# One core, all engines: instruction orders and PSUM banks of a Mamba, attention and ternary FFN layer laid out anew

## What was changed

The helper functions stay, and so do the calculations. New are the order of the calls in the lists of ScalarE, TensorE, GpSimd and VectorE, the table of PSUM banks, and the waits between TensorE's calls that follow from both. Calls of one kind stand together more often: three channel blocks of a chunk, or up to four sequences. ScalarE's list loads its two tables 15 times instead of 21 (eight and seven instead of eleven and ten). The diff, cut to its core:

```diff
-T_BANKS = ((0, 1), (4, 5), (7, 3), (5, 1), (7, 1), (7, 0), (1, 1), (4, 5))
+T_BANKS = ((0, 1), (6, 7), (1, 7), (3, 6), (2, 3), (2, 5), (3, 4), (0, 6))
-XP_BANKS = (2, 1, 7, 7, 4, 5, 5, 6)
+XP_BANKS = (0, 0, 3, 0, 0, 7, 5, 4)
...
 # ScalarE
             silu_gate_in(0, 1)
+            first_tap(1, 2)
+            silu_gate_in(0, 2)
+            silu_input(0, 1)
+            silu_input(0, 2)
+            silu_input(1, 0)
             scale(2)
-            first_tap(1, 1)
-            silu_input(0, 1)
-            silu_gate_in(0, 2)
-            silu_input(0, 2)
-            first_tap(1, 2)
...
             take_v(1, 1)
             square_scores(4)
             square_scores(5)
+            square_scores(6)
+            square_scores(7)
             take_sums(4)
-            square_scores(6)
+            take_sums(5)
+            take_sums(6)
+            take_sums(7)
...
 # TensorE
             turn_in(0, 0)
             turn_in(0, 1)
-            pe.wait_ge(xt_ready, 2)
+            project_in(0, 1)
             project_in(0, 0)
-            project_in(0, 1)
...
 # GpSimd
             add_first(0, 0)
+            add_first(0, 1)
+            add_first(0, 2)
+            gate(0, 0)
+            gate(0, 1)
+            gate(0, 2)
             rest(1, 2)
             step_times_input(1, 0)
             step_times_input(1, 1)
-            add_first(0, 1)
-            add_first(0, 2)
-            gate(0, 0)
             step_times_input(1, 2)
-            gate(0, 1)
-            gate(0, 2)
             rest(2, 0)
+            rest(2, 1)
+            rest(2, 2)
+            step_times_input(2, 0)
+            step_times_input(2, 1)
+            step_times_input(2, 2)
...
 # VectorE
             largest_shortfall(0)
+            error(1, 0)
             memoryless_states(0, 0)
-            input_times_b(0, 1)
+            raise_flag(0)
+            error(1, 1)
+            skip(0, 0)
+            memoryless_states(0, 1)
+            memoryless_states(0, 2)
+            skip(0, 1)
             scan_first(0, 0)
-            skip(0, 0)
-            error(1, 0)
+            scan_first(0, 1)
             times_c(0, 0)
```

More of the change, by code:

```diff
@@ L59 @@
[L59 to L68, removed]
@@ L644, in _ @@
[L644 to L647, removed]
+            magnitude(2, 0)
+            exponential(2, 0)
+            positive_part(2, 0)
+            one_plus(2, 0)
+            positive_part(2, 1)
+            magnitude(2, 1)
+            exponential(2, 1)
+            one_plus(2, 1)
+            decays(1, 0)
+            decays(1, 1)
             magnitude(2, 2)
-            exponential(2, 1)
-            positive_part(2, 1)
@@ L878, in _ @@
+            take_input(3)
+            take_attention(6)
             silu_gate(0)
-            take_sums(6)
+            silu_gate(1)
+            square_hidden(0)
+            silu_gate(2)
+            silu_gate(3)
+            square_hidden(1)
+            take_q(2, 0)
+            square_hidden(2)
+            take_q(2, 1)
+            take_attention(7)
             take_k(2, 0)
-            square_hidden(0)
-            take_input(1)
-            take_q(2, 0)
             take_k(2, 1)
-            silu_gate(1)
@@ L953, in _ @@
-            take_input(10)
-            take_attention(15)
-            square_hidden(9)
-            silu_gate(10)
+            silu_gate(9)
+            take_input(10)
+            take_input(11)
+            silu_gate(10)
+            square_hidden(8)
+            silu_gate(11)
+            square_hidden(9)
+            take_hidden(3)
             take_hidden(4)
-            take_input(11)
-            silu_gate(11)
+            take_hidden(5)
+            take_hidden(6)
+            square_hidden(10)
@@ L1270, in _ @@
+            project_x(1)
+            pe.wait_ge(bc_ready, 2)
+            pe.wait_ge(conv[0], 9)
+            pe.wait_ge(conv[2], 9)
+            pe.wait_ge(dbl_ready, 2)
+            project_steps(1)
+            pe.wait_ge(delta_ready, 1)
+            spread_b(0)
+            pe.wait_ge(delta_ready, 3)
+            spread_cg(0)
+            pe.wait_ge(conv[1], 9)
             count_short(0)
             pe.wait_ge(bx_ready, 3)
+            turn_in(3, 0)
+            pe.wait_ge(flag_ready, 1)
@@ L1281, in _ @@
+            project_x(2)
+            pe.wait_ge(delta_ready, 4)
+            pe.wait_ge(p_done, 3)
+            pe.wait_ge(sz_ready, 9)
+            project_steps(2)
+            pe.wait_ge(delta_ready, 5)
+            project_out(0, 0)
+            pe.wait_ge(conv[0], 12)
+            project_out(0, 1)
+            pe.wait_ge(conv[1], 12)
             spread_b(1)
-            project_rest(3, 0)
-            pe.wait_ge(sz_ready, 9)
-            pe.wait_ge(p_done, 3)
+            pe.wait_ge(bc_ready, 3)
@@ new lines, in _ @@
+            values(2)
+            pe.wait_ge(bx_ready, 24)
+            scores(3)
+            pe.wait_ge(flag_ready, 8)
+            project_out(6, 0)
+            pe.wait_ge(nm_out, 2)
+            turn_sums(0)
+            pe.wait_ge(sq_ready, 10)
+            turn_sums(1)
+            pe.wait_ge(t_ready, 24)
+            values(3)
+            project_in(7, 2)
+            project_rest(7, 2)
+            states_pe(7)
+            pe.wait_ge(attn_ready, 1)
+            project_out(6, 1)
+            pe.wait_ge(attn_ready, 2)
@@ L1515, in _ @@
-            pe.wait_ge(attn_ready, 3)
+            turn_x(1)
+            pe.wait_ge(nm_out, 4)
+            project(0)
+            pe.wait_ge(p_done, 24)
+            project(1)
+            turn_sums(2)
+            turn_sums(3)
             pe.wait_ge(x_out, 4)
             project_qk(1, 0)
+            pe.wait_ge(attn_ready, 4)
+            project_qk(1, 1)
+            pe.wait_ge(h_added, 13)
+            turn_attention(2)
             pe.wait_ge(h_added, 14)
-            pe.wait_ge(nm_out, 4)
@@ new lines, in _ @@
+            values(6)
+            project_out(7, 0)
+            values(7)
+            turn_sums(4)
+            turn_sums(5)
+            project_out(7, 1)
+            turn_attention(4)
+            turn_attention(5)
+            pe.wait_ge(h_added, 15)
+            turn_sums(6)
+            turn_sums(7)
+            turn_input(0)
+            turn_x(2)
+            pe.wait_ge(att_out, 5)
+            project(4)
+            pe.wait_ge(att_out, 6)
+            turn_input(1)
+            pe.wait_ge(attn_ready, 7)
@@ L1576, in _ @@
-            pe.wait_ge(k_out, 6)
-            turn_attention(5)
-            pe.wait_ge(qxt_ready, 2)
-            pe.wait_ge(attn_ready, 6)
-            scores(7)
-            pe.wait_ge(y_done, 2)
-            pe.wait_ge(sg_ready, 2)
+            turn_attention(6)
+            pe.wait_ge(h_att, 5)
+            project(5)
+            pe.wait_ge(qxt_ready, 3)
+            project_up(2, 1)
+            pe.wait_ge(qxt_ready, 4)
+            project_up(2, 0)
+            pe.wait_ge(att_out, 7)
+            project_up(3, 1)
@@ L1671, in _ @@
-            project_up(5, 0)
+            pe.wait_ge(yt_ready, 2)
+            project(11)
             pe.wait_ge(v_out, 8)
-            turn_hidden(1)
-            turn_attention(11)
-            pe.wait_ge(attn_ready, 12)
-            project(10)
-            pe.wait_ge(y_done, 6)
-            turn_input(6)
+            pe.wait_ge(yt_ready, 3)
+            scores(13)
+            pe.wait_ge(h_att, 12)
+            pe.wait_ge(sq_ready, 38)
+            scores(14)
             pe.wait_ge(sq_ready, 39)
@@ L1739, in _ @@
-            pe.wait_ge(sg_ready, 9)
+            turn_attention(14)
+            turn_input(8)
+            pe.wait_ge(y_done, 8)
+            turn_input(9)
+            pe.wait_ge(attn_ready, 16)
+            turn_attention(15)
+            pe.wait_ge(h_att, 13)
+            turn_input(10)
+            pe.wait_ge(h_att, 14)
+            project_down(2)
+            pe.wait_ge(qxt_ready, 9)
+            project(14)
+            pe.wait_ge(qxt_ready, 10)
+            project(15)
+            project_up(8, 1)
@@ L1765, in _ @@
+            project_up(10, 1)
+            pe.wait_ge(sg_ready, 10)
+            project_up(10, 0)
+            project_up(11, 1)
+            turn_hidden(5)
+            pe.wait_ge(y_done, 9)
+            turn_hidden(6)
+            pe.wait_ge(y_done, 10)
+            project_up(11, 0)
+            pe.wait_ge(sg_ready, 11)
+            project_down(3)
             pe.wait_ge(sg_ready, 12)
+            project_down(4)
+            pe.wait_ge(y_done, 11)
             turn_input(12)
-            pe.wait_ge(h_att, 16)
@@ L2601, in _ @@
+            convolve(5, 0, 1)
+            states_dve(3)
+            convolve(5, 0, 2)
             error(4, 2)
-            states_dve(3)
             convolve(5, 2, 1)
+            delta(4, 1)
+            convolve(5, 0, 3)
             convolve(5, 2, 2)
+            convolve(5, 2, 3)
             delta(4, 2)
+            convolve(6, 0, 1)
+            convolve(6, 0, 2)
             input_times_b(4, 0)
-            convolve(5, 2, 3)
```

(168 more changed lines are left out.)

1812 lines of the change are left out of this document (756 added, 1056 removed).

## The computation

```python
x = emb[ids]                                    # 16 x 128 x 192
for i in range(2):                              # Mamba block, inner width 384, 16 states
    xr, res = split(rmsnorm(x) @ in_proj)       # 192 -> 2 * 384
    xr = silu(causal_conv4(xr) + conv_b)
    dt, B, C = split(xr @ x_proj)
    delta = softplus(dt @ dt_proj + dt_b)
    h = scan(exp(delta * A), delta * B * xr)    # along the 128 tokens
    x = x + ((h . C) + xr * D) * silu(res) @ out_proj
q, k, v = layernorm(x) @ w_qkv                  # 12 heads of 16
a = relu(1 + qk + qk**2 / 2); a = a / sum(a)
x = x + (a @ v) @ w_proj + b_proj
up, gate = bitlinear(layernorm(x), w_in)        # activations to 8 bits, weights to -1, 0, 1
x = x + bitlinear(silu(gate) * up, w_out)       # hidden width 512
```

## The kernel as it stood

| | before |
|---|---|
| median of three runs | 373.78 us (373.08 to 373.88) |
| profiled execution | span 368.3 us, 6291 instructions |
| PE busy | 298.6 us (81%) |
| DVE busy | 301.1 us (82%) |
| ACT busy | 286.5 us (78%) |
| POOL busy | 201.6 us (55%) |
| chain of waits, by engine | PE 33%, DVE 20%, issue 17%, POOL 15%, ACT 13% |

### Profiler output for the unedited kernel

The page is one execution under the profiler, slowest core; times in us unless marked ns, Lnnn a source line. Parts: engine busy times, 40 slices in busy tenths (PEclk is TensorE's granted clock), DMA queues, the critical chain, the costliest instruction groups (busy, mean ns, idle before and its releaser), DMA issues.

```text
span 368.3 us, 6291 instructions
## 1 busy us (share of the span) xinstructions
PE 298.6 (81%) x1714; PEld 167.9 (46%) x1714; DVE 301.1 (82%) x772; ACT 286.5 (78%) x596; POOL 201.6 (55%) x190
## 2 busy tenths in 40 slices
PE   0099966995688897886879689899999999998784
PEld 0144422323246362325553337574856774666443
DVE  3037899979979999999899997973557598899997
ACT  2349999867799889899995989865657996897663
POOL 6753035983586955747978739546103334247460
PEclk9999995799999999998999999999999999999869
DMA  6993000000000000000000000000000000000012
GB/s 156 112 285 86 1 2 0 0 3 0 0 2 1 1 2 0 2 0 2 1 0 4 0 0 4 3 0 2 1 3 2 2 1 2 13 13 21 12 36 84
DMA packets 7135, 7.88 MB, mean 21 GB/s; under 512 B 1643, under 2 KB 6138, under 8 KB 7098
## 3 DMA queue, kind: packets, MB, share of 16 engines
q1 hardware_dynamic: 5464, 5.71, 5.2%
q0 software_dynamic: 768, 1.57, 3.3%
q10 hardware_dynamic: 866, 0.17, 0.2%
HBM read 5.87 MB, written 1.57 MB: 20 GB/s over the span
## 4 chain that ended last, share of the span: by engine, by line
PE 33%; DVE 20%; issue 17%; POOL 15%; ACT 13%; DMA 1%; DVEq 0%; ACTq 0%; POOLq 0%
PE bank L1014 5%; POOL du L1871 4%; POOL pair L1877 3%; DVE arena L2210 3%; PE bank L1146 3%; PE bank L1115 3%; PE bank L1195 3%; PE bank L1159 3%; POOL arena L1865 3%; PE bank L1020 2%; PE bank L1181 2%; POOL arena L1883 2%; DVE arena L2223 2%; PE bank L1118 2%; DVE pair L2180 2%
## 5 line engine op out<-in xcount | busy, mean ns | idle before, releaser
L1014 PE MATMUL bank<-ring,win 128*128 128x512 f32 x96 | 51.9, 676 | 17.4 <-ACT ring L384 5.6
L2180 DVE SCALAR_TENSOR_TENSOR pair<-bank,cw,pair 128x504 f32<-128x504 f32 (+2 forms) x72 | 51.1, 737 | 9.5 <-ACT pair L337 7.2
L1883 POOL TENSOR_TENSOR arena<-arena 128x512 f32<-128x512 f32 x24 | 37.0, 1546 | 31.7 <-DVE arena L2223 19.2
L1865 POOL TENSOR_TENSOR arena<-arena,dl 128x512 f32<-128x512 f32 x24 | 32.6, 1364 | 36.1 <-DVE dl L2172 34.3
L1096 PE MATMUL bank<-wout,pair 128*128 128x192 f32 x192 | 37.7, 353 | 7.5 <-DVE arena L2204 2.6
L1096 PEld LDWEIGHTS bank<-wout,pair 128*128 128x128 f32 x192 | 34.0, 205 | 13.2 <-issue 4.7
L1014 PEld LDWEIGHTS bank<-ring,win 128*128 128x128 f32 x96 | 18.5, 211 | 43.6 <-issue 20.0
L1871 POOL TENSOR_TENSOR du<-dl,pair 128x512 f32<-128x512 f32 x24 | 32.1, 1349 | 2.7 <-DVE dmin L2189 2.7
L2210 DVE TENSOR_TENSOR_SCAN arena<-arena 128x512 f32<-128x512 f32 x24 | 31.2, 1309 | 0.0
L1877 POOL TENSOR_TENSOR pair<-pair,arena 128x512 f32<-128x512 f32 x24 | 30.2, 1276 | 0.0
L1902 POOL TENSOR_TENSOR pair<-pair,gout 128x512 f32<-128x512 f32 x16 | 20.8, 1300 | 11.4 <-DVE pair L2390 5.8
(11 more groups left out here) (175 smaller groups left out, 832.4 us busy)
## 6 DMA issues: line engine op xcount, KB each, us to landing
out<-h SPq DMA_DIRECT2D x16, 96.0 KB, 1.6
win<-in_w SPq DMA_DIRECT2D x2, 384.0 KB, 3.8
arena<-ffn_in_t SPq DMA_DIRECT2D x1, 768.0 KB, 8.1
wout<-out_w SPq DMA_DIRECT2D x2, 288.0 KB, 3.5
win_rest<-in_w SPq DMA_DIRECT2D x2, 192.0 KB, 3.5
arena<-ffn_out_t SPq DMA_DIRECT2D x1, 384.0 KB, 9.1
wa<-w_qkv SPq DMA_DIRECT2D x1, 384.0 KB
h<-emb,idx POOLq DMA_INDIRECT x16, 5.6
```

Of the source, the lines that this page charges most:

```text
L1014: nc.tensor.matmul(bank[:, IN_BANKS[j][m], :], win[:, j // NG, m * P:(m + 1) * P], xtr[:, j % 2, i, :], start=True, stop=False)
L1865: nc.gpsimd.tensor_tensor(relu_s[:, c, :], relu_s[:, c, :], dl[:, j % NG, c, :], ALU.subtract).then_inc(rest_done, 1)
L1883: nc.gpsimd.tensor_tensor(yv[:, c, :], yv[:, c, :], bx[:, c, :], ALU.add).then_inc(yv_done, 1)
L2180: nc.vector.scalar_tensor_tensor(acc, seqs(bank[:, IN_BANKS[j][c], :])[:, :, 0:LEN - tap], cw[:, j // NG, c, TAPS - 1 - tap:TAPS - tap], a ...
```

## Forecast, written ahead of the run

VectorE was taken to pace 40 to 240 us and TensorE 240 to 320, with busy times fixed. Savings of 4.4 + 1 + 2 less 3 us of new waits gave about 4.4 us less: 369.4 us, range 360 to 378.

## On the chip

New time over old: 0.965, so faster.

The changed kernel takes 359.41 us (median of four runs, 357.88 to 364.68) against 373.43 us before (369.89 to 373.88). The ratio is 0.965, with a 95% interval of 0.960 to 0.971, so about 13 us are gained. Executions of one kernel differ by up to some 3%, so the ratios here leave out those over 1.5% above the quickest, medians stand over all, and the two profiled spans (368.3 us, among the quickest of before, and 362.8 us, the longest of after) lie closer together than the medians.

What follows compares the result with a forecast made beforehand.

Steps and rivals of the forecast that it cites:

- 7.4 us of savings: Whole kernel: 4.4 us of VectorE's waits, 1 us of table loads and 2 us of clock, before 3 us taken back.
- 4.4 us of VectorE's waits: 40 to 240 us: VectorE idles 14.1 us, 8.8 on other engines' order; another order removes about half, 4.4 us.
- VectorE sets the pace from 40 to 240 us, TensorE from there to 320, and the last 49 us are a mixed tail.: VectorE busy 185.9 of 200 us, then TensorE 77.9 of 80 with clock 1.00, then a mixed tail of 49 us.
- Busy times stay; only waits and clock can be won.: Whole kernel: convolutions, scans, products and matmuls are kept, so only engine waits and clock losses can be won.
- Six table loads fewer are worth 1 us, as ScalarE paces nothing.: ScalarE: six of 21 loads go, 1.28 us each; counted as 1 us, which the waits already partly hold.
- two loads on the chain of waits: ScalarE: of the six table loads that go, two were said to stand on the chain of waits; 1.28 us each.
- The clock held between 58 and 76 us returns 2 us.: 58 to 76 us: granted clock is 0.67, a matmul costs 0.945 us instead of 0.43; holding it returns about 2 us.
- Grouping GpSimd's products makes new waits of 3 us.: Orders in threes and fours: three GpSimd products delay the first consumer some 2.5 us; 3 us taken back.

## Afterwards

### Why the forecast of 369 us fell short

The forecast was 369.4 us, 4.4 us won; the kernel takes 359.4 us, about 13 us less than before (ratio 0.965, 0.960 to 0.971). The direction was right, largely by luck: of the 7.4 us of savings that it counted, 4.4 us of VectorE's waits and 2 us of clock did not come at all, and the main cause stood in no term. One of its six steps stood but for the tail, one had its direction right and its size wrong, and four failed.

**Main cause: VectorE does more of its work while TensorE paces.** From 250 to 320 us TensorE sets the pace (68.4 of 70 us busy before, 69.8 after), and VectorE worked 46.3 us of it before and 53.5 after. The new order takes the attention of the second group of four sequences sooner and its up-projections in the feed-forward network (FFN) in one go: the scores of the group's last sequence end at 263.7 instead of 280.4 us, and by 280 us seven up-projections are done where there were four, though the first starts later (273.4 against 268.3 us). From 320 us to the end VectorE paces again, busy at 93% before (44.8 of 48.3 us) and 88% after (37.5 of 42.8 us), so the end moves with the work left at 320 us, which fell by 7.2 us; the span fell by 5.5. About 2.9 of the 7.2 us are held starts that no longer occur in the tail (operations of VectorE that start while GpSimd runs an operation of its own and last until past its end); the rest is work done sooner, 155 operations of VectorE after 320 us where there were 180. Putting the FFN's first steps some 10 us later took VectorE's work in the stretch down to 41.8 us and the kernel to 377.0 us, above its old time. That run also made TensorE idle 8.4 us and lowered its clock, so it shows that what is lost in the stretch is not made up later, but gives no price, and that the moved work makes the gain is in part argued from the rows. The traces hold 5.5 us of the 13, and 7.5 us with the second trace of the changed kernel (360.8 us); the rest lies between executions of which no trace was kept.

**Second cause: six table loads of ScalarE fewer, about 5.6 us of the 13 by the ratios.** With three pairs put back ahead of SiLU steps, the ratio is 0.980 instead of 0.965, so 2.0% stays without this cause, and so do VectorE's 52.4 us in the stretch. By the medians of all executions hardly anything stays (370.21 us against 371.06), so which of the two causes is the larger is not settled. Nor do prices of single parts add up to the gain: the table loads, the tail's old order (ratio 0.978) or the old orders before 250 us (0.992), each put back alone, take a third or more of it.

Point by point:

- *VectorE sets the pace from 40 to 240 us, TensorE from there to 320, and the last 49 us are a mixed tail.* The first two held after the change too: VectorE 182.4 of 200 us, then TensorE 79.8 of 80. The tail was misread: VectorE was busy 44.8 of its 48.3 us, so it paced there, and work of VectorE done before 320 us comes off the end.
- *Busy times stay; only waits and clock can be won.* This step failed, and it is the one that hid the gain. VectorE's busy time fell from 301.1 to 297.2 us with the same 772 operations, because fewer of them start behind an operation of GpSimd and are held up by it. Their durations, added up, fell by 7.5 us, and 7.4 of these are held time, the time of each above the lower quartile of its kind (15.9 us before, 8.5 after). And the 23.7 us (70 - 46.3) that VectorE idled from 250 to 320 were passed over because it was not the pace setter there; they were the room in which it then did 7.1 us more.
- *4.4 us of VectorE's waits go in the scan stage.* This did not happen. From 40 to 250 us its idle time rose by 3.6 us (16.3 to 19.9); the wait for the first taps of the convolution stayed (4.2 and 4.1 us) and one of 3.2 us on the output projection was new. Held time fell by 3.1 us before 250 us (9.8 to 6.7), and the two about cancel: the last scan starts at 242.15 us before and at 242.25 us after.
- *Six table loads fewer are worth 1 us, as ScalarE paces nothing.* The direction was right; the term was too small, and its reason did not hold. Three pairs put back cost about 5.6 us by the ratios and 4.6 us in the trace: ScalarE paces nothing, but its SiLU stands ahead of the output projection that VectorE waits for, and from 90 to 170 us that wait grew from 1.7 to 7.6 us. In its longest piece TensorE first idled 1.82 us for the SiLU steps, and then its clock was 0.64 and 24 matmuls took 6.21 us instead of 4.17. Nor were there two loads on the chain of waits before, as counted, but three (at 46.58, 70.94 and 236.93 us). The Trainium skill, "ScalarE: Activation LUTs", section "What ACT_TABLE_LOAD costs", puts a switch at about 1283 ns for the load and some 1380 ns of drain. The rows agree with the first number (1283 ns); the drain does not show in them, as the next activation begins 0.01 us behind the load and ScalarE idles 0.2 us in all ahead of the 15 loads, and here the measurement decides.
- *The clock held between 58 and 76 us returns 2 us.* It fell further there, from 0.67 to 0.62, and the span's mean from 0.954 to 0.929. The kernel got quicker all the same. Clock and time still go together from one execution to the next: of eight executions of the changed kernel those at 0.937 to 0.942 took 356.8 to 358.1 us, those at 0.929 took 360.3 to 364.7. In the tail the clock rose, from 0.79 to 0.97 after 345 us. No run tests this alone, but VectorE idled only 3.5 of the tail's 48.3 us before the change and 5.3 of 42.8 after it, so a quicker TensorE could win 3.5 us there at most.
- *Grouping GpSimd's products makes new waits of 3 us.* The sign was wrong in sum. VectorE's waits on GpSimd from 40 to 240 us fell from 2.9 to 0.6 us, and held starts became fewer: after the change no rounding of the hidden values takes over 482 ns, where the longest took 1534. This goes with the order: with new orders only before 250 us 3.2 us of held time stay in the tail, with new orders only after 250 us 0.7. That it is the grouping, which leaves spans free of products, is not shown. Eight GpSimd products added in the tail brought two long roundings back (1247 and 1058 ns) and cost 4 us by the ratios; in the trace VectorE's busy time rose by 2.7 us.

Two kinds of operations suggest that held starts are a conflict over SBUF and not a wait for data. A 128x192 rounding, from SBUF to SBUF, takes 1.35 us behind a GpSimd product and 0.30 without one. The taps of the convolution, with one input in PSUM, are not held: the 54 of before that overlap a GpSimd instruction have a median of 739 ns and none takes over 750, and the 18 others have one of 737 ns. The Trainium skill, "SBUF — State Buffer", section "Who interferes with whom", says that a VectorE instruction with two SBUF inputs contends with a GpSimd instruction that reads SBUF, that between one in a two-port mode (which tensor_scalar, the rounding's operation, can enter) and a GpSimd instruction the one that issues first blocks the other for its whole length, and that a VectorE instruction with at most one SBUF input outside these modes does not contend. The trace agrees in the rounding and in the taps.

What stays open: the exact share of the loads (5.6 us by the ratios, with 4 us of uncertainty, and nearly the whole gain by the medians of all executions), how much of the rest is held starts, what the new table of PSUM banks does apart from the new order, which no run separates, and what the seams cost where old and new orders are joined. New orders only before 250 us win 1.2%, only after it 0.8%, and both 3.5%. The difference lies in the stretch from 250 to 320 us, where VectorE works 46.2 and 48.8 us with one half and 53.5 with both, but some of it is waits that the joint itself makes.

### What to carry to other kernels

Where one engine paces a stretch and another paces the stretch behind it, look at the second engine's idle time in the first: work moved into it can come off the end (here VectorE did 7.1 us more in it and had 7.2 us less left behind it, 2.9 of these by fewer held starts), while an order judged by waits alone sees nothing. Before calling busy times fixed, compare the longest with the median duration of an operation; here the SBUF-only operations of VectorE at two to four times their median had all met a GpSimd product, and the order of the two can free them. Price a table load by who waits behind the activation that follows it, not by ScalarE's share of the span.

### What was not expected of the hardware

- A small VectorE operation can pay as much as a large one: the addition on the 128x4 mean squares took 1170 ns instead of 170 behind a GpSimd product. A held operation ends soon after the product does: 0.03 us in this case, 0.12 us for the 128x192 rounding, 0.28 us for the 128x512 one. Both sides can lose: before the change ten 128x512 operations of GpSimd that began 0.1 to 0.9 us into a scan of VectorE took 2.05 to 2.20 us instead of about 1.27, and ended some 1.07 us after the scan. None of the long operations before the change began behind one of GpSimd's square roots on 128x1 tiles.
- Two table loads of the same set in a row left only one in the trace (15 loads with six doubled), so a price of loads needs sets that alternate.
- A lower mean clock of TensorE (0.929 against 0.954) went with a kernel that is 3.5% quicker: the falls lie before 240 us, where VectorE paces, and from 240 to 345 us the clock is 1.00 in both.
